# Attention scores in ten full chunks a unit, with both masks added by TensorE

### Which function is being tuned?

```python
q = q * cos + rotate_half(q) * sin
k = k * cos + rotate_half(k) * sin
scores = jnp.einsum('bhqd,bhkd->bhqk', q, k) * scale
causal = jnp.triu(jnp.ones((S, S), dtype=bool), k=1)
scores = jnp.where(causal, -jnp.inf, scores)
attn = jax.nn.softmax(scores, axis=-1)
out = jnp.einsum('bhqk,bhkd->bhqd', attn, v)
...
x = x + attention(layernorm(x))
x = x + ffn(layernorm(x))   # top-1 of 16 experts, and a shared expert
```

### Which lines change?

Both sides of a unit now go in ten chunks of exactly 512 columns. Four chunks ("diag") hold the four diagonal blocks of one head each; the other six hold blocks below the diagonal: two "far" and two "mid" chunks of two heads x 256 columns, two "mix" chunks of 4 x 128. Only the diag chunks get a mask, and one 512-column product adds it, on the query side and now on the key side too, in the same steps. The selections of GpSimd are gone. The pieces of the b chunk and the a chunk of a step are issued in turn. The maxima of a row come in up to four parts, which one small added reduction joins. All four value products of a unit run in the next unit, those of the last unit in the tail, and the other tasks have new places.

```diff
-CHUNKS = ([(3, h, 1) for h in range(4)] + [(2, h, 1) for h in range(4)]
-          + [(1, 0, 2), (1, 2, 2), (0, 0, 2), (0, 2, 2)])
-NC = len(CHUNKS)
+def query_chunk(kind, z, j=0):
+    if kind == "far":
+        return kind, z, j, [(0, 3, 0, 2), (1, 3, 0, 2)]
+    if kind == "mid":
+        return kind, z, j, [(0, 2, 0, 2), (1, 2, 0, 2)]
+    if kind == "mix":
+        return kind, z, j, [(0, 1, 0, 1), (1, 1, 0, 1), (0, 3, 2, 1), (1, 3, 2, 1)]
+    return kind, z, j, [(j, q, q, 1) for q in range(TB)]
+QUERY_CHUNKS = [query_chunk("diag", 1, 0), query_chunk("far", 1), query_chunk("diag", 0, 0), query_chunk("far", 0),
+                query_chunk("diag", 1, 1), query_chunk("mid", 1), query_chunk("diag", 0, 1), query_chunk("mid", 0),
+                query_chunk("mix", 1), query_chunk("mix", 0)]
+def key_chunk(kind, z, j=0):
+    if kind == "far":
+        return kind, z, j, [(0, 0, 2, 2), (1, 0, 2, 2)]
+    if kind == "mid":
+        return kind, z, j, [(0, 1, 2, 2), (1, 1, 2, 2)]
+    if kind == "mix":
+        return kind, z, j, [(0, 0, 1, 1), (1, 0, 1, 1), (0, 2, 3, 1), (1, 2, 3, 1)]
+    return kind, z, j, [(j, k, k, 1) for k in (0, 2, 1, 3)]
+KEY_CHUNKS = [key_chunk("diag", 0, 0), key_chunk("far", 0), key_chunk("diag", 1, 0), key_chunk("far", 1),
+              key_chunk("diag", 0, 1), key_chunk("mid", 0), key_chunk("diag", 1, 1), key_chunk("mid", 1),
+              key_chunk("mix", 0), key_chunk("mix", 1)]
+NC = len(KEY_CHUNKS)
+HEAD_BLOCKS = 12
+KEY_BLOCK = [0, 6, 4, 10]
+PT_LEN = HU * HEAD_BLOCKS * P
...
-        out += [(1, "pv", (u - 1, 2)), (2, "pv", (u - 1, 3)), (5, "ott", u - 1)]
+        out += [(2, "pv", (u - 1, 0)), (4, "pv", (u - 1, 1)), (4, "pv", (u - 1, 2)), (6, "pv", (u - 1, 3)),
+                (8, "ott", u - 1)]
     if g == 0 and 0 < b < B:
-        out += [(3, "v", b)]
+        out += [(8, "v", b)]
     if u + 1 < U:
-        out += [(5, "mt", u + 1)]
-    if u < U:
-        out += [(6, "pv", (u, 0)), (10, "pv", (u, 1))]
+        out += [(4, "mt", u + 1)]
     if g == 2 and b + 2 < B:
-        out += [(7, "xn1t", b + 2)]
+        out += [(6, "xn1t", b + 2)]
     if g == 3 and b + 2 < B:
-        out += [(at, "proj", (b + 2, i)) for i, at in enumerate((0, 2, 7, 9))]
-    if g == 0 and b > 0:
-        out += [(8, "attnt", b - 1), (10, "wo", b - 1)]
+        out += [(at, "proj", (b + 2, i)) for i, at in enumerate((0, 2, 4, 6))]
     if g == 1 and b > 0:
-        out += [(8, "xn2t", b - 1), (10, "logits", b - 1)]
+        out += [(0, "attnt", b - 1), (2, "wo", b - 1)]
     if g == 2 and b > 0:
-        out += [(3, "rank", b - 1)]
+        out += [(2, "xn2t", b - 1), (4, "logits", b - 1), (6, "rank", b - 1)]
     if u >= U - 2:
         k0 = (u - (U - 2)) * (EARLY // 2)
-        out += [(at, "early", k0 + k) for k, at in enumerate((0, 4, 7, 9))]
+        out += [(at, "early", k0 + k) for k, at in enumerate((0, 3, 6, 8))]
...
-TAIL = [("pv", (U - 1, 2)), ("pv", (U - 1, 3)), ("silu", (0, 0)), ("gate", (2, 0)), ("silu", (0, 1)),
+TAIL = [("pv", (U - 1, kt)) for kt in range(TB)] + [("silu", (0, 0)), ("gate", (2, 0)), ("silu", (0, 1)),
...
-        ident_mask = sb("ident_mask", [P, 1 + HU, P], BF16)
+        ident_mask = sb("ident_mask", [P, 1 + 2 * HU, P], BF16)
         identb, mask = ident_mask[:, 0, :], ident_mask[:, 1:1 + HU, :]
+        key_mask = ident_mask[:, 1 + HU:1 + 2 * HU, :]
...
-                block_, h0, n = CHUNKS[i]
-                w, g, c, h0 = width(block_), u % UB, NC * u + i, other_half(h0)
+                kind, z, j0, pieces = QUERY_CHUNKS[i]
+                g, c = u % UB, NC * u + i
                 if u == 0:
                     if i < HZ:
                         pe.wait_ge(stack_copied[0], i + 1)
@@ -462,20 +482,23 @@
                 to = a_ring[c % len(a_ring)]
                 if warm:
                     pe.matmul(to[:, :], identb, mask[:, :, :], start=True, stop=True)
-                for j in range(n):
-                    z, slot_ = place_of(HU * g + h0 + j)
-                    rows_z = slice(HALF * z, HALF * z + KS)
-                    pe.matmul(to[:, j * w:(j + 1) * w], qst[rows_z, slot_, block_ * P:(block_ + 1) * P],
-                              kst[rows_z, slot_, 0:w], start=(j == 0), stop=False, skip_group_check=True,
-                              tile_position=(HALF * z, 0))
-                diag = to[:, 0:n * w].rearrange("p (j w) -> p j w", j=n)[:, :, w - P:w]
-                pe.matmul(diag, identb, mask[:, 0:n, :], start=False, stop=True,
-                          skip_group_check=True).then_inc(a_full, 1)
+                rows_z = slice(HALF * z, HALF * z + KS)
+                col = 0
+                for n, (j, q, k0, nk) in enumerate(pieces):
+                    diag = kind == "diag"
+                    mm = pe.matmul(to[:, col:col + nk * P], qst[rows_z, HZ * g + j, q * P:(q + 1) * P],
+                                   kst[rows_z, HZ * g + j, k0 * P:(k0 + nk) * P], start=(n == 0 or not diag),
+                                   stop=not diag, skip_group_check=diag, tile_position=(HALF * z, 0))
+                    col += nk * P
+                    if n + 1 < len(pieces) or diag:
+                        yield True
+                if kind == "diag":
+                    mm = pe.matmul(to[:, :], identb, mask[:, :, :], start=False, stop=True, skip_group_check=True)
+                mm.then_inc(a_full, 1)
             def b_chunk(u, i):
-                block_, h0, n = CHUNKS[i]
-                w, g, c, kt = width(block_), u % UB, NC * u + i, 3 - block_
+                g, c = u % UB, NC * u + i
                 if i == 0:
                     pe.wait_ge(mrow_loaded[u % 2], 32 * (u // 2 + 1))
                     if u < 1:
@@ -485,13 +508,26 @@
                 elif c == 0:
                     pe.wait_ge(proj1_read, 4)
                 to = b_ring[c % len(b_ring)]
-                for j in range(n):
-                    z, slot_ = place_of(HU * g + h0 + j)
-                    rows_z = slice(HALF * z, HALF * z + KM)
-                    mm = pe.matmul(to[:, j * w:(j + 1) * w], kst[rows_z, slot_, kt * P:(kt + 1) * P],
-                                   qst[rows_z, slot_, kt * P:S], start=True, stop=True,
-                                   tile_position=(HALF * z, 0))
+                kind, z, j0, pieces = KEY_CHUNKS[i]
+                rows_z = slice(HALF * z, HALF * z + KM)
+                col = 0
+                for n, (j, kt, q0, nq) in enumerate(pieces):
+                    diag = kind == "diag"
+                    mm = pe.matmul(to[:, col:col + nq * P], kst[rows_z, HZ * g + j, kt * P:(kt + 1) * P],
+                                   qst[rows_z, HZ * g + j, q0 * P:(q0 + nq) * P], start=(n == 0 or not diag),
+                                   stop=not diag, skip_group_check=diag, tile_position=(HALF * z, 0))
+                    col += nq * P
+                    if n + 1 < len(pieces) or diag:
+                        yield True
+                if kind == "diag":
+                    mm = pe.matmul(to[:, :], identb, key_mask[:, :, :], start=False, stop=True, skip_group_check=True)
                 mm.then_inc(b_full, 1)
+            def together(*chunks):
+                left = list(chunks)
+                while left:
+                    left = [chunk for chunk in left if next(chunk, False)]
...
                     u, kt = arg
-                    g, w, off = u % UB, S - kt * P, PT_OFF[kt]
-                    pe.wait_ge(masked, TB * u + kt + 1)
+                    g = u % UB
+                    pe.wait_ge(b_read, NC * (u + 1))
                     if kt == 0:
...
-                                       pt[:, u % 2, off + j * w:off + (j + 1) * w],
+                                       pt_heads[:, u % 2, j, KEY_BLOCK[kt] * P:(KEY_BLOCK[kt] + TB - kt) * P],
                                        start=(kt == 0), stop=(kt == TB - 1), tile_position=(0, 32 * j))
...
-                    b_chunk(u, i)
                     if u + 2 < U:
-                        a_chunk(u + 2, i)
+                        together(b_chunk(u, i), a_chunk(u + 2, i))
+                    else:
+                        together(b_chunk(u, i))
...
             def exp_chunk(u, i):
-                block_, h0, n = CHUNKS[i]
-                w, c, kt = width(block_), NC * u + i, 3 - block_
+                c = NC * u + i
                 act.wait_ge(b_full, c + 1)
                 if i == 0 and u >= 2:
                     act.wait_ge(pv_done, TB * (u - 1))
-                off = PT_OFF[kt] + h0 * w
-                nc.scalar.activation(pt[:, u % 2, off:off + n * w], b_ring[c % len(b_ring)][:, 0:n * w], ACT.Exp,
+                kind, z, j, pieces = KEY_CHUNKS[i]
+                heads = slice(HZ * z, HZ * z + HZ)
+                blocks = pt_heads[:, u % 2, :, :].rearrange("p h (b w) -> p h b w", w=P)
+                if kind == "far":
+                    to, scores = blocks[:, heads, 2:4, :], "p (a b w) -> p a b w"
+                elif kind == "mid":
```

(127 more changed lines are left out.)

### Where does the old version spend its time?

The page is one execution under the profiler, slowest core; times in us unless marked ns, Lnnn a source line. Parts: engine busy times, 40 slices in busy tenths (PEclk is TensorE's granted clock), DMA queues, the critical chain, the costliest instruction groups (busy, mean ns, idle before and its releaser), DMA issues.

```text
span 343.2 us, 6160 instructions
## 1 busy us (share of the span) xinstructions
PE 310.6 (90%) x1965; PEld 139.4 (41%) x1966; DVE 223.5 (65%) x622; ACT 158.7 (46%) x353; POOL 137.4 (40%) x169
## 2 busy tenths in 40 slices
PE   7898999998999989799989899999988759999992
PEld 3432222343244432244342344342257425666661
DVE  7889565677577769976777977757467803333331
ACT  1410164564375634556554576556553004555550
POOL 3019011343564533735523122513217732555563
PEclk9999555799899969999898899899999998999998
DMA  7265128423317905135422031103002241443310
GB/s 226 76 231 137 47 67 253 141 92 104 113 49 247 231 21 154 46 97 185 121 69 83 16 95 51 49 2 95 0 3 93 95 133 57 122 115 104 85 50 0
DMA packets 31654, 33.94 MB, mean 99 GB/s; under 512 B 3992, under 2 KB 25374, under 8 KB 31612
## 3 DMA queue, kind: packets, MB, share of 16 engines
q1 hardware_dynamic: 29864, 30.39, 30.0%
q0 software_dynamic: 1760, 3.16, 2.7%
HBM read 19.62 MB, written 14.51 MB: 99 GB/s over the span
## 4 chain that ended last, share of the span: by engine, by line
PE 66%; DVE 20%; issue 4%; POOL 3%; DMA 2%; ACT 2%; POOLq 0%; SPq 0%; DVEq 0%; ACTq 0%
PE b L491 12%; PE ot L566 11%; PE a L706 8%; DVE mx L917 7%; PE a L472 5%; PE p L498 3%; PE b L472 3%; PE p L543 2%; PE b L715 2%; PE b L724 2%; PE ot L724 2%; PE a L592 2%; PE p L553 2%; PE a L468 1%; PE p L579 1%
## 5 line engine op out<-in xcount | busy, mean ns | idle before, releaser
L771 ACT ACTIVATE pt<-b 128x512 f32<-128x512 f32 (+1 forms) x192 | 98.3, 529 | 99.7 <-PE b L491 98.7
L917 DVE TENSOR_REDUCE mx<-a 128x1 f32<-128x512 f32 (+3 forms) x128 | 75.8, 601 | 29.6 <-PE a L472 28.5
L1370 POOL TENSOR_SCALAR_AFFINE_SELECT pt<-pt 128x512 f32<-128x512 f32 x64 | 41.0, 641 | 123.8 <-ACT pt L771 123.8
L491 PE MATMUL b<-qst,kst 54*128 54x128 bf16 (+3 forms) x256 | 72.7, 329 | 0.4
L566 PE MATMUL ot<-pt,vaug 128*32 128x128 f32 (+3 forms) x512 | 55.9, 512 | 0.6 <-POOL pt L1370 0.6
L468 PE MATMUL a<-kst,qst 48*128 48x512 bf16 (+3 forms) x160 | 50.0, 345 | 1.0 <-DVE kst L1172 0.7
L917 DVE TENSOR_REDUCE mx<-b 128x1 f32<-128x512 f32 (+1 forms) x64 | 37.4, 585 | 18.8 <-PE b L472 18.4
L491 PEld LDWEIGHTS b<-qst,kst 54*128 54x128 bf16 x256 | 19.0, 95 | 62.4 <-ACT pt L771 28.9
L1433 POOL DMA_INDIRECT out<-pt x31 | 30.1, 972 | 31.1 <-DVE pt L1279 30.8
L1271 DVE TENSOR_TENSOR pt<-a,pt 128x256 f32<-128x256 f32 x31 | 13.2, 425 | 42.2 <-ACT pt L869 41.3
L706 PE MATMUL a<-wgu_sb,pt 128*128 x62 | 33.5, 624 | 0.0
(11 more groups left out here) (183 smaller groups left out, 460.4 us busy)
## 6 DMA issues: line engine op xcount, KB each, us to landing
wgu_sb<-in_w_gu SPq DMA_DIRECT2D x16, 256.0 KB, 3.4
pt<-rows_scr SPq DMA_DIRECT2D x31, 128.5 KB, 2.1
rows_scr<-zrow SPq DMA_DIRECT2D x7, 514.0 KB, 4.2
qst<-q_scr SPq DMA_DIRECT2D x30, 96.0 KB, 2.8
kst<-k_scr SPq DMA_DIRECT2D x30, 96.0 KB, 2.9
wdn_sb<-in_w_dn SPq DMA_DIRECT2D x16, 128.0 KB, 3.5
q_scr<-parts SPq DMA_DIRECT2D x4, 384.0 KB, 2.6
k_scr<-parts SPq DMA_DIRECT2D x4, 384.0 KB, 3.2
```

The costliest lines, as they stand in the source:

```text
L491: mm = pe.matmul(to[:, j * w:(j + 1) * w], kst[rows_z, slot_, kt * P:(kt + 1) * P], qst[rows_z, slot_, kt * P:S], start=True, stop=True, t ...
L771: nc.scalar.activation(pt[:, u % 2, off:off + n * w], b_ring[c % len(b_ring)][:, 0:n * w], ACT.Exp, scale=SCALE).then_inc(b_read, 1)
L917: nc.vector.tensor_reduce(mx[:, u % 2, block_, h0:h0 + n], a_ring[c % len(a_ring)][:, 0:n * w].rearrange("p (j w) -> p j w", j=n), AX.X, A ...
L1370: nc.gpsimd.affine_select(out=v, in_=v, pattern=[[0, HU], [1, P]], compare_op=ALU.is_ge, fill=fill, base=0, channel_multiplier=-1).then_in ...
```

### What were the times without the change?

| | before |
|---|---|
| time, median of 3 (lowest to highest) | 343.17 us (340.08 to 344.04) |
| time of the profiled execution / its span | 344.98 us / 343.2 us |
| TensorE matmuls busy | 310.6 us (90%) |
| VectorE busy | 223.5 us (65%) |
| ScalarE busy | 158.7 us (46%) |
| GpSimd busy | 137.4 us (40%), selections 41.0 us of it |
| chain that ended last | TensorE 66%, VectorE 20% |
| mean granted TensorE clock, share of full speed | 0.912 |

### What was predicted before the run?

TensorE's instruction stream was taken to bound the units: chunks from 5.7 to 4.7 us, less 0.5 us for weight loads, net 7 us over 14 units, 2 us back in the tail; 338 us from 343.17, range 328 to 350.

### What happened to the run time?

Change in run time: +2.1%.

The changed kernel takes 349.12 us (median of 4 runs, 348.46 to 351.74), the kernel before 343.61 us beside it: ratio 1.021, 95% interval 1.011 to 1.031. In later runs beside each other the changed kernel had a median of 347.5 us and the one before 340.53 us.

What follows compares the result with a forecast made beforehand.

Steps and rivals of the forecast that it cites:

- TensorE's instruction stream bounds a unit: Attention units: TensorE, busy 129.37 of 140 us, sets their length, 12.7 us each, so a shorter stream shortens them.
- VectorE keeps some of the gain as waits: Attention units: VectorE, the next limit at about 9.9 us a unit, is near enough to keep some gain as waits.
- 2 us back in the tail: After the last unit: two more value products come there and cost 2 us.
- The chunk arithmetic: TensorE's chunks in a unit: 5.7 us before, 4.7 us after, with 0.86 us for each diagonal pair of chunks.
- A change between the half array and the full array: TensorE's chunks in a unit: twelve such changes become four, which outweighs 2,048 added mask columns.
- The rival that was named: Small pairs: weight loads not hidden, 0.10 us more each, 1.6 us a unit, about 353 us; slower had chance 0.25.
- the 0.03 us a pair: TensorE's 16 more small pairs a unit: weights not expected to stay hidden, about 0.03 us each, 0.5 us a unit.
- the net 0.5 us a unit: Attention units: the gain from shorter chunks less the weight loads, 0.5 us a unit over 14 units, 7 us.
- GpSimd's selections: Masking on GpSimd: selections end well ahead of their use, so removing them saves almost nothing.
- VectorE's work: VectorE in a unit: ten reductions hold as many columns as the twelve, plus a small reduction; about 9.9 us a unit.

### Why was the prediction wrong?

**What it said, in short.** TensorE's instruction stream bounds a unit; with ten chunks it gets shorter by about 1 us a unit, of which 0.5 us was set against weight loads; VectorE keeps some of the gain as waits; 7 us less over 14 units, 2 us back in the tail, 338 us. Measured were 349.12 us against 343.61 us, a ratio of 1.021.

**The step that failed** is that TensorE's stream bounds the unit, so that a shorter stream on the busiest engine shortens the unit, with VectorE "near enough to keep some of the gain as waits". The waits kept all of it and more, and the sum had no term for where the tasks between the chunks stand. Over the 13 units between ScalarE's third and sixteenth copy of the maxima (one a unit), TensorE's busy time fell from 158.6 to 147.7 us, 0.84 us a unit, while its idle time rose from 11.8 to 26.8 us, and the 13 units from 170.4 to 174.5 us. (That is a second trace of the changed kernel; the first, of 173.9 us, lacks 25 records of mask products there.) With the key mask left out the same 13 units took 174.2 us: TensorE was busy for 6.6 us less and idle for 6.4 us more. Part of that is the granted clock, 0.90 without the mask. But in a unit where it was 1.00 in both (from the sixth to the seventh of these copies, below "the unit at full clock"), TensorE was busy for 0.87 us less without the mask, and the unit took 12.78 us and not 13.03 us.

**The main cause** is a point of meeting without slack. Once in a unit TensorE transposes the maxima of the next unit, behind its chunk 4, and needs VectorE's last step on them. The change added a fifth step, the joining reduction, so that the last one stands behind VectorE's chunk 4, and moved the transposes from chunk 5 to chunk 4; the kernel before had two chunks between them. With its three banks TensorE may be up to three chunks ahead of VectorE, but here it has to let VectorE catch up, and then VectorE has nothing to do until TensorE has made the next chunk. With two of VectorE's five steps taken together behind chunk 0, and nothing else changed, the kernel took 343.24 us and not 349.12 us, a ratio to the kernel before of 1.004 (1.000 to 1.009) and not 1.021 (1.011 to 1.031); the 13 units took 167.7 us and not 173.9 us, and the unit at full clock 12.57 us and not 13.03 us. The listed wait was only 5.3 us. With two value products moved away from in front of the transposes it was 14.7 us, and the kernel took 358.22 us.

**The second cause** is of the same kind: ScalarE copies the bank of the value products (to `ots`), and TensorE transposes the copy. The transposes stand two chunks behind the last value product, and ScalarE, whose instructions the kernel gives in this order, copied ots behind the exponential of chunk 7. TensorE waited 8.1 us for the copy in the 13 units. The copy put in front of that exponential, beside the sooner maxima, gave 339.81 us, a ratio of 0.995 (0.990 to 1.000), and 13 units of 165.4 us, against 167.7 us without it at the same clock of 0.94. In the unit at full clock it took off 0.51 us, with the late maxima and with the sooner ones, so there it weighs as much as the missing slack (0.46 us). Against the kernel before the 13 units are 5.0 us shorter with both, but its clock was 0.92, and over the whole kernel the gain is 0.5%. How much the shorter chunks gain is seen better in the unit at full clock: 12.06 us, and 12.45 us with the old chunks and the tasks at the same places. So there is a gain of 0.4 us in that unit, once both waits are out.

**What stays open.** A third wait came with the change: for the DMA that brings the maxima to the key side, 3.3 to 3.8 us in the 13 units, where the kernel before has none listed, and 6.6 us with both waits out. No run removed it.

**The last unit** was put at 2 us of loss, for value products in the tail. It lost 3.6 us (16.6 to 20.2 us between the last copies of the maxima and of ots), and not by that: the old chunks with all four last products in the tail took 17.0 us. TensorE's idle time in it rose from 0.6 to 3.9 us, its busy time from 16.0 to 16.4 us. The early copy brought 20.2 to 18.5 us, so the late copy is 1.7 us of it; the rest wasn't separated.

**What was right.** The chunk arithmetic: a diagonal step was to take 0.86 us and took 0.86 us (160.39 to 161.25 us of the trace). A change between the half array and the full array costs about 0.1 us: from a 512-column product to a mask product it was 0.33 us (160.50 to 160.83 in the trace of before), from one 512-column mask product to the next, without a change, 0.23 us (160.71 to 160.94 in that of the changed kernel). The Trainium skill, page "TensorEngine Tiling (Array Packing)", section "Key Properties", states that changing the tiling mode drains TensorE. The traces agree with that. The rival that was named, weight loads that show and cost 0.10 us a pair, did not come about: small pairs follow at 0.06 us, each with two loads of 0.09 us. No run shows the 0.03 us a pair that the sum set against them either. How well the net 0.5 us a unit was sized depends on the clock: busy time fell by 0.84 us a unit over the 13 units, and by 0.4 us in the unit at full clock, against the old chunks with the tasks at the same places (11.69 to 11.27 us). GpSimd's selections were held to be worth almost nothing, and TensorE had waited for them for 0.6 us in all in the kernel before. VectorE's work was rightly said to stay (129.7 us in the stretch before, 126.3 after).

**What could have been read before the run.** The diff showed both numbers that matter, the fifth step at chunk 4 and the transposes at chunk 4. That TensorE was busy for 90% of the span was taken to mean that it bounds every unit. The Trainium skill, page "Perfetto Trace Analysis", section "Identifying the Most-Contended Engine", holds that matmul busy time is no good measure of how near TensorE is to its limit. No run here measures that limit; what they show is that the share fell from 90% to 84% (82% by the trace with missing records) and the kernel got slower.

### What carries over to other kernels?

When engines run through the same list of chunks and hand side results to each other, count for each of these the chunks between the step that makes it and the step that takes it, on both engines, before and after a change. With none, TensorE stopped here in most of the units, whatever its busy time said, and making it less busy turned into longer waits. A listed wait shows only what the work in front of it doesn't cover: 5.3 us were listed, and moving two products away from in front of it made them 14.7 us. An edit that only gave the slack back took 6.2 us from the same stretch. And before a difference between two stretches is read, their clocks have to be compared; a unit that ran at the same clock in both is the better witness.

### What did the hardware show that was not expected?

One and the same kernel (before), in 21 runs on one chip, took 339.54 us at a mean granted TensorE clock of 0.935 and 350.39 us at 0.885: 3% between runs, which is as much as most of the differences told here. The cut into stages, with busy and idle time and the clock of each, was steadier: the changed kernel's stretch was 173.9 and 174.5 us in two traces, while the runs' times went from 343.5 to 351.7 us. These two executions differ by 3.9 us (349.29 and 345.4 us), and the difference arose early, between the first and the second copy of the maxima: 14.62 us at a clock of 0.65 and 10.89 us at 1.00.

Where TensorE had fewer waits, its clock was at times lower: 0.97 over the stretch with about 27 us idle (spread products, early copy, late maxima; 31.9 us in the trace, less an estimated 5 us for 22 missing products) and 0.92 with 19.3 us idle (the same, maxima at once). The run without the key mask had 0.90 with 33.2 us idle, so that this is no rule; what set the clock was not looked into.
